# Layer 0: the first half's products in order of vertical displacement, begun during the weight sums, the last of them on VectorE

### Which function is being tuned?

```python
def bilin(img, bx, by, m):
    x0 = jnp.floor(bx)
    y0 = jnp.floor(by)
    wx = (bx - x0)[..., None]
    wy = (by - y0)[..., None]
    ...
    samp = (v00 * (1 - wx) + v01 * wx) * (1 - wy) + (v10 * (1 - wx) + v11 * wx) * wy
    return jnp.einsum('hwpc,hwp->hwc', samp, m)
```

### What does the change do?

The first half takes its products by vertical displacement, 0 to 4, and a product waits only for the terms that its displacement needs (3, 6 or 9). The second half keeps displacement 2 first and then goes 0, 1, 3, 4. Product 24 moves from GpSimd to VectorE; its general-path addition stays with GpSimd, which does it after product 25 and after VectorE's 25th, and TensorE waits for it. ScalarE puts all nine set-aside weights back into PSUM, in three copies in place of two. One filler matmul in place of three stands ahead of the weight sums.

```diff
@@ -81,7 +81,7 @@
                (0, 2): [((1, 3), (0, 3)), ((0, 1), (0, 3))],
                (2, 0): [((0, 3), (1, 3)), ((0, 3), (0, 1))],
                (2, 2): [((1, 3), (1, 3)), ((0, 1), (0, 3)), ((1, 3), (0, 1))]}
-POOL_PRODUCTS = (24, 25, 26, 29, 31, 33, 35, 37, 39, 41, 43, 45, 49)
+POOL_PRODUCTS = (25, 26, 29, 31, 33, 35, 37, 39, 41, 43, 45, 49)
 REACH = H
 PADDED = H + 2 * REACH
 
@@ -461,10 +461,10 @@
             return eng.scalar_tensor_tensor(dst if tap == 8 else acc3, tap3_view(i, tap), wt, acc3, ALU.mult, ALU.add)
 
 
-        ORDER = [2, 1, 3, 0, 4]
+        ORDERS = [0, 1, 2, 3, 4], [2, 0, 1, 3, 4]
         plan = []
         for hf in range(HALVES):
-            for j in ORDER:
+            for j in ORDERS[hf]:
                 first = len(plan)
                 shared = [n in POOL_PRODUCTS for n in range(first, first + ND)]
                 turns = [sorted(range(ND), key=lambda p: shared[p]).index(p) for p in range(ND)]
@@ -473,7 +473,7 @@
         by_pool = [n in POOL_PRODUCTS for n in range(len(plan))]
         last_of_half = [len(plan) // 2 - 1, len(plan) - 1]
         slots = {(i, j): n for n, (hf, j, i) in enumerate(plan[:len(plan) // 2])}
-        dve_second = [(i, j) for j in ORDER for i in range(ND) if not by_pool[plan.index((1, j, i))]]
+        dve_second = [(i, j) for j in ORDERS[1] for i in range(ND) if not by_pool[plan.index((1, j, i))]]
         second = {at: slot for slot, at in enumerate(dve_second)}
 
         def first_weight_at(slot):
@@ -484,7 +484,7 @@
 
             hf, j, i = plan[n]
             if by_pool[n]:
-                return Wd1[:, i, j, :] if hf else first_rest[:, n - PSUM_WEIGHTS, :]
+                return Wd1[:, i, j, :]
             slot = second[i, j] if hf else n % PSUM_WEIGHTS
             bank, at = (4, 0)[hf] + slot // 4, slot % 4
             return psum[:, bank, at * XG:(at + 1) * XG]
@@ -509,8 +509,10 @@
                 eng.wait_ge(s_wd[hf], 1)
             elif hf:
                 eng.wait_ge(s_wd[1], second[i, j] // 4 + 2)
-            elif n >= PSUM_WEIGHTS:
-                eng.wait_ge(s_wd[0], n // 4 - 2)
+            else:
+                eng.wait_ge(s_wka, 3 * min(j, 2) + 3)
+                if n >= PSUM_WEIGHTS:
+                    eng.wait_ge(s_wd[0], n // 4 - 2)
             if j == 2:
                 eng.wait_ge(s_halo, 32)
             else:
@@ -657,9 +659,9 @@
             sp.dma_start(XSc[0::2, PAD + XX:], XSc[1::2, PAD:2 * PAD]).then_inc(s_halo, 16)
             sp.wait_ge(s_halo, 32)
             for hf in range(HALVES):
-                for a, j in enumerate(ORDER[1:]):
+                for j in (0, 1, 3, 4):
                     if hf:
-                        sp.wait_ge(s_acc, ND * (a + 2))
+                        sp.wait_ge(s_acc, ND * (ORDERS[0].index(j) + 1))
                     d = 2 * (j - 2)
                     for b in range(B):
                         lo, hi = b * 64 + max(0, -d), b * 64 + 64 - max(0, d)
@@ -873,7 +875,7 @@
             keep_clock(2, 7)
             pe.wait_ge(s_exp, 8)
             sum_over_taps(1, 0, XG, SUM_BANKS[2])
-            keep_clock(3, 7)
+            keep_clock(1, 7)
             opened = set()
             for n in range(9):
                 ky, kx = divmod(n, 3)
@@ -895,9 +897,11 @@
             for n, (hf, j, i) in enumerate(plan):
                 first, last = n % (ND * ND) == 0, n % (ND * ND) == ND * ND - 1
                 if by_pool[n]:
-                    pe.wait_ge(s_pp, upto_pool[n])
+                    pe.wait_ge(s_pp, upto_pool[n] + (n > ND * ND))
                 else:
                     pe.wait_ge(s_pd, upto_dve[n])
+                if n == last_of_half[0]:
+                    pe.wait_ge(s_pp, 2)
                 for xx in range(XX):
                     m = pe.matmul(psum[:, 4 * hf + xx // 4, xx % 4 * P:(xx % 4 + 1) * P], prods[n % NB][:, xx * P:(xx + 1) * P],
                                   ident, start=(first and xx % 4 == 0), stop=last, is_transpose=True, skip_group_check=True)
@@ -1565,7 +1569,7 @@
             v.scalar_tensor_tensor(mask[:, 1], mask[:, 1], within, sm_t[:, 1].unsqueeze(1).to_broadcast([P, K2, XG]),
                                    ALU.mult, ALU.mult).then_inc(s_mask, 1)
             v.tensor_scalar(dw3s[:, 0:9], col("dw3_w", 0, 9), bn_inv[:, 2:3], None, ALU.mult)
-            dve.wait_ge(s_wka, 9)
+            dve.wait_ge(s_wk, 9)
             for n in range(len(plan)):
                 if not by_pool[n]:
                     await_product_inputs(dve, n)
@@ -2053,9 +2057,10 @@
             act.wait_ge(s_wka, 9)
             a.activation(first_rest.rearrange("p d g -> p (d g)"), psum[:, 0:3, :].rearrange("p t q -> p (t q)")[:, 0:9 * XG], ACT.Copy).then_inc(s_wd[0], 1)
             act.wait_ge(s_wd[0], 1)
-            for q in range(2):
+            for q in range(3):
                 act.wait_ge(s_pd, 4 * (q + 1))
-                a.activation(psum[:, 4 + q, :], first_rest[:, 4 * q:4 * q + 4, :].rearrange("p d g -> p (d g)"), ACT.Copy).then_inc(s_wd[0], 1)
+                rest = first_rest[:, 4 * q:min(4 * q + 4, 9), :].rearrange("p d g -> p (d g)")
+                a.activation(psum[:, 4 + q, 0:rest.shape[1]], rest, ACT.Copy).then_inc(s_wd[0], 1)
 
             def copy_sampled(hf, q):
                 a.activation(outT[:, hf, 4 * q:4 * q + 4, :], psum[:, 4 * hf + q, :].rearrange("p (x q) -> p x q", x=4),
@@ -2391,12 +2396,16 @@
             for n in range(len(plan)):
                 if by_pool[n]:
                     await_product_inputs(pool, n)
-                    if n in last_of_half:
+                    if n == last_of_half[1]:
                         me.link(product(g, n))
                         add_general(pool, g, any_beyond, n)
                         g.memset(small[:, 443:444], 0.0).then_inc(s_pp, 1)
                     else:
                         product(g, n).then_inc(s_pp, 1)
+                    if n == ND * ND:
+                        pool.wait_ge(s_pd, upto_dve[last_of_half[0]])
+                        add_general(pool, g, any_beyond, last_of_half[0])
+                        g.memset(small[:, 443:444], 0.0).then_inc(s_pp, 1)
 
             pool.wait_ge(s_acc, len(plan))
             pool.wait_ge(s_mask, 2)
```

### What did one profiled run look like?

The page is one execution under the profiler, slowest core; times in us unless marked ns, Lnnn a source line. Parts: engine busy times, 40 slices in busy tenths (PEclk is TensorE's granted clock), DMA queues, the critical chain, the costliest instruction groups (busy, mean ns, idle before and its releaser), DMA issues.

```text
span 665.2 us, 10686 instructions
## 1 busy us (share of the span) xinstructions
PE 617.3 (93%) x4526; PEld 362.4 (54%) x4526; DVE 395.9 (60%) x574; ACT 215.1 (32%) x345; POOL 187.9 (28%) x127
## 2 busy tenths in 40 slices
PE   2978999989999999999999899999999999999965
PEld 2575577778998465444422265644545535575322
DVE  5997997998763889438435533340012355545987
ACT  4904570000201151122566412146322220042463
POOL 6740004999995006501200000004011100000140
PEclk9997999999999999999999999999999999999998
DMA  6029900068600080716564770004161454600003
GB/s 220 1 47 133 133 7 1 1 96 127 155 2 1 13 291 2 315 38 220 192 228 162 241 224 1 0 1 140 51 135 50 103 131 71 97 12 0 1 1 126
DMA packets 51885, 62.69 MB, mean 94 GB/s; under 512 B 4340, under 2 KB 39860, under 8 KB 50508
## 3 DMA queue, kind: packets, MB, share of 16 engines
q1 hardware_dynamic: 51836, 62.00, 36.6%
HBM read 28.66 MB, written 10.49 MB: 59 GB/s over the span
## 4 chain that ended last, share of the span: by engine, by line
PE 75%; POOL 10%; DVE 6%; ACT 5%; issue 2%; DMA 1%; POOLq 0%; SPq 0%; DVEq 0%
PE psum L1171 8%; PE psum L902 6%; PE psum L1151 6%; PE psum L1007 6%; PE psum L1129 4%; PE psum L1237 4%; PE psum L946 4%; POOL arena L2370 4%; PE psum L844 4%; PE psum L1201 3%; PE psum L1112 3%; POOL arena L2384 2%; PE psum L1044 2%; PE psum L912 2%; PE psum L1187 2%; PE psum L1090 2%
## 5 line engine op out<-in xcount | busy, mean ns | idle before, releaser
L902 PE MATMUL psum<-arena 128*128 128x128 f32 x800 | 92.8, 274 | 7.1 <-DVE arena L503 5.8
L902 PEld LDWEIGHTS psum<-arena 128*128 128x128 f32 x800 | 86.9, 140 | 13.4 <-DVE arena L503 10.7
L503 DVE TENSOR_TENSOR arena<-arena,psum 128x2048 f32<-128x2048 f32 x37 | 82.0, 2283 | 15.7 <-PE psum L902 12.6
L1171 PE MATMUL psum<-arena 32*32 32x450 f32 (+2 forms) x1728 | 56.7, 563 | 0.0
L1788 DVE TENSOR_SCALAR arena<-psum 128x512 f32<-128x512 f32 x16 | 9.9, 685 | 66.5 <-PE psum L1171 66.5
L503 POOL TENSOR_TENSOR arena<-arena 128x2048 f32<-128x2048 f32 x13 | 47.6, 3690 | 0.8 <-PE psum L902 0.8
L2234 ACT ACTIVATE arena<-psum 128x512 f32<-128x512 f32 x32 | 18.9, 598 | 73.1 <-PE psum L1187 73.1
L1151 PE MATMUL psum<-arena 128*128 128x512 f32 x96 | 41.9, 594 | 0.0
L1007 PE MATMUL psum<-arena 128*128 128x496 f32 (+1 forms) x96 | 40.5, 583 | 0.0
L1171 PEld LDWEIGHTS psum<-arena 32*32 32x32 f32 x1728 | 27.3, 103 | 19.6 <-issue 12.9
L2418 POOL MEMSET arena<- 128x256 f32 x1 | 0.3, 313 | 114.6 <-DVE arena L1401 114.6
(11 more groups left out here) (251 smaller groups left out, 1111.0 us busy)
## 6 DMA issues: line engine op xcount, KB each, us to landing
arena<-arena SPq DMA_DIRECT2D x98, 128.0 KB, 3.0
arena<-fc_w_dram SPq DMA_DIRECT2D x10, 1024.0 KB, 8.8
bounce<-arena SPq DMA_DIRECT2D x32, 256.0 KB, 2.5
arena<-bounce SPq DMA_DIRECT2D x32, 256.0 KB, 4.9
arena<-arena SPq DMA_DIRECT2D x16, 480.0 KB
arena<-x_dram SPq DMA_DIRECT2D x4, 512.0 KB, 5.1
out_dram<-arena SPq DMA_DIRECT2D x3, 512.0 KB, 2.6
arena<-sp_w_dram SPq DMA_DIRECT2D x1, 1152.0 KB
```

The source lines that it names most:

```text
L503: return eng.tensor_tensor(prods[n % NB].rearrange("p (x g c) -> p x g c", g=GH, c=CG), shifted(hf, j, i), weight, ALU.mult)
L902: m = pe.matmul(psum[:, 4 * hf + xx // 4, xx % 4 * P:(xx % 4 + 1) * P], prods[n % NB][:, xx * P:(xx + 1) * P], ident, start=(first and xx ...
L1171: m = pe.matmul(to[:, :, ys[0]:ys[1], xs[0]:xs[1]], conv_w[n % 3][rows, s, f, :], at[:, :, ys[0] + dy:ys[1] + dy, xs[0] + dx:xs[1] + dx], ...
```

### How long did it take before?

| | |
|---|---|
| median of three runs | 668.63 us (666.06 to 669.96) |
| the profiled execution's own time | 666.97 us |
| its span in the trace | 665.2 us |
| granted TensorE clock, mean over the span | 0.987 |
| TensorE matmul, busy | 617.3 us (93%) |
| VectorE, busy | 395.9 us (60%) |
| ScalarE, busy | 215.1 us (32%) |
| GpSimd, busy | 187.9 us (28%) |
| products on VectorE (L503) | 37, mean 2283 ns |
| products on GpSimd (L503) | 13, mean 3690 ns |

### Faster or slower?

Change in run time: -0.49%.

The changed kernel takes 664.32 us, the median of 15 runs (663.09 to 668.49), against 667.67 us for the kernel before, run beside it 15 times. The ratio is 0.9951, with a 95% interval from 0.9935 to 0.9968: between 2.1 and 4.3 us less. The profiled execution took 663.9 us, with a span of 662.2 us.

What follows compares the result with a forecast made beforehand. GpSimd's second-half weights, then its products 24 to 26, for which TensorE waits, bound the stretch. Product 26 comes 4.0 us earlier, part goes back, leaving TensorE 3.2 us ahead; 668.6 less 3.3 is 665.3 us, range 662.0 to 668.2.

Steps and rivals of the forecast that it cites:

- two of its outcomes: Whole kernel's time: faster by over 0.5%, chance 0.47, and within 0.5%, chance 0.47.
- GpSimd's product 26 decides when the second half runs free: Before the last 24 products: TensorE waits for product 26 until 170.90 us; whatever moves that moves the end.
- VectorE starts 3.6 us earlier and does 25 products at 2.20 us each: First half: without its 3.03 us idle, VectorE starts at about 107.6 instead of 111.21 and ends 25 products at 162.6.
- The feared slowing to 2.5 us a product: VectorE's products under the weight sums: at 2.5 us each, product 26 ends at 174.3, kernel 672 us; slower outcome 0.06.
- Dropping two fillers is worth 0.6 us: Ahead of the weight sums: they begin about 1.1 us earlier, but GpSimd's chain starts only 0.6 us earlier.
- GpSimd waits for VectorE's 25th product, and product 26 comes 4.0 us earlier: After product 25 (162.5): GpSimd waits, adds a branch of about 0.5 us; product 26 runs 163.2 to 166.9, 4.0 earlier.
- Products 27 and 28, VectorE's first two of the second half, hold TensorE 0.3 to 0.4 us each: Start of second half: VectorE restarts at 166.7; products ready at 169.0 and 171.2 each hold TensorE 0.3 to 0.4 us.

### Why was the prediction right, and where its terms were off?

The main cause of the 3.3 us is that VectorE and GpSimd, which both feed TensorE, were each one step from being the limit, and the change eased both at once: VectorE starts its products during the weight sums, and GpSimd has one product less (number 24, the last of the first half) ahead of number 26, for which TensorE stood waiting. Within the stretch of the trace from the first masked hat (the vertical interpolation weights times the mask) to layer 0's output projection the kernel before takes 124.72 us. One filler in place of three is worth 0.78 us. With that done, giving product 24 to VectorE without the early start left the stretch at 124.33 us, and the early start without the move left it at 124.01 us, where it was 123.94 us with neither; both together took 2.57 us off it (121.37 us). By the time of the whole kernel, undoing the early start alone gave 667.72 us (0.9992 of the kernel before beside it), undoing the move alone 667.18 us (0.9975), and the full change 664.32 us (0.9951). The share of runs at a lower granted clock does not explain this: over the runs with a mean clock of 0.984 or more the medians are 667.8 us for the kernel before, 667.0 us with the early start undone, 666.6 us with the move undone, and 663.7 us for the full change.

The forecast was 665.3 us. Nearly all of the 1.0 us between it and 664.32 us is its base, 668.6 us, the median of three runs, where 15 runs gave 667.67 us; the forecast difference of 3.3 us was met. Its own terms give 3.2 us, which it took off as 3.3. The ratio of 0.9951 lies at the border of 0.5% that parts two of its outcomes, each given 0.47, and its interval, 0.9935 to 0.9968, holds both.

- *GpSimd's product 26 decides when the second half runs free.* Right for the kernel before: TensorE waited for it until 170.90 us. With product 24 back on GpSimd it waited again until 169.85 us, and 0.71 us was left of the gain in the stretch (124.01 us against 124.72), about what the dropped fillers are worth alone.
- *VectorE starts 3.6 us earlier and does 25 products at 2.20 us each.* Right, and a little too careful. It took 55.04 us for 25 and began at 106.80 us, 17.80 us into the stretch, against 21.72 before (111.21 - 89.49): 3.9 us earlier. The feared slowing to 2.5 us a product did not come. What makes this possible is the order: vertical displacement 0 needs only the first three of the nine weight terms, and product 0 began without a wait while TensorE still summed the later ones, until 109.73 us. VectorE's products read the image from SBUF and the weight from PSUM, and GpSimd's work beside them kept its pace: its first instruction of the second half's weights took 2.64 us in the kernel before, while VectorE stood idle, and 2.65 us in the kernel after, beside VectorE's products, and its products of terms took 1.92 us in the mean in both. From that first instruction to its first product GpSimd took 51.42 us, against 51.22 before. The Trainium skill's page "SBUF — State Buffer", section "Who interferes with whom", says that VectorE shares a port with GpSimd, and that an instruction of VectorE with at most one input in SBUF and outside the two-port modes does not contend there. The trace agrees with that for the whole 55 us. What product 24 would cost with its weight left in SBUF, no run here shows.
- *Dropping two fillers is worth 0.6 us.* Right in kind, a little low: 0.78 us, by the kernel before with that one edit. The sums began 1.06 us earlier (2.87 us into the stretch against 3.93), and VectorE's wait of 0.60 us before its last term went. VectorE's last three weight terms also run closer together without the wait in their midst: 3.83 us for all three, against 2.66 for two, 0.60 of waiting and 1.36 for the third.
- *GpSimd waits for VectorE's 25th product, and product 26 comes 4.0 us earlier.* Here the step was off. VectorE was done at 161.84 us and GpSimd with product 25 at 162.02 us, so GpSimd did not wait at all, with 0.18 us to spare. Its branch, the general-path addition for product 24, took 0.21 us (162.02 to 162.23) of the 0.5 us allowed, and product 26 came 4.4 us earlier (165.98 - 89.00 = 76.98 us into the stretch, against 81.41). Of that, 0.60 us came from the earlier end of GpSimd's weights and 3.83 us from the product that it no longer makes first. With the early start undone GpSimd did wait, 3.06 us.
- *Products 27 and 28, VectorE's first two of the second half, hold TensorE 0.3 to 0.4 us each.* The mechanism was right and its size too small. The waits were 0.40 and 0.23 us, but each product that TensorE has to wait around also takes longer: 1.97 us for its 16 transposes, whose ends the profile models, against 1.76 when the next ones stand ready. By the starts alone, from product 26 to product 28 it took 170.55 - 165.98 = 4.57 us where two products run free in 3.51 us: 1.06 us given back, where 0.8 was reckoned (4.0 less 3.2).

So 4.4 less 1.06 makes the 3.35 us of the stretch, where 4.0 less 0.8 made 3.2 in the forecast: two terms were off by a few tenths of a microsecond, and nearly cancelled. That they did is luck. Behind the stretch nothing took the gain back that the runs could show; the rest of the kernel took 451.0 to 454.2 us in five traces, with the same code, and that spread is nearly as large as the gain.

What limits now, by the chain of waits, is different: product 24's transposes, ScalarE's copies of the second half's weights into the freed banks, then VectorE's products 27 and 28. VectorE stands 4.17 us there, where it stood 5.51 us before.

### What carries over to other kernels?

When two engines feed a third and both finish near the same time, moving work between them and starting one of them earlier may each be worth nothing, and only the pair pays: run each half alone before judging either. Ordering work by what each piece needs can turn a wait for a whole sum into no wait at all, here without one more product or sum. When a change is worth half a per cent, measure it between two landmarks in the trace that enclose it, because the rest of a long kernel moves by as much from run to run.

### What did the runs show of the hardware?

- The 15 runs of the changed kernel spread over 5.4 us, and their mean granted TensorE clock goes with it: the ten with 0.984 to 0.990 took 663.1 to 664.5 us, the five with 0.978 to 0.981 took 665.9 to 668.5 us. The code is the same, and the spread is larger than the gain.
- Two fillers less cost no clock. In the stretch that holds the weight sums the granted clock stayed at 1.00, the 2.4 GHz level, as before (window from 86 to 130 us, the kernel before and then the kernel after: length, then busy us and instructions of PE, PEld, DVE, ACT and POOL, the granted clock, the share of DMA and GB/s):

```profile
86.00:130.00 44.00, 41.90 (x255) 33.19 (x255) 40.06 (x30) 12.17 (x17) 21.29 (x11) 1.00 0.01 1
...
86.00:130.00 44.00, 43.12 (x283) 35.82 (x283) 43.78 (x31) 11.73 (x16) 22.57 (x12) 1.00 0.14 28
```

- The same product (128 x 2048 f32) takes 2.29 us on VectorE and 3.69 us on GpSimd, a ratio of 1.61; VectorE reads the weight from PSUM, GpSimd from SBUF. The Trainium skill's page "GPSIMD Engine Reference", section "Engine selection", puts operations with two inputs on GpSimd at about twice VectorE's time; the trace is milder here, where one operand of the product is a weight repeated over 16 channels. Whether that is the reason, no run shows.
